# A gated cross-attention kernel: values, router products and biases placed elsewhere, output products one step later

### Which function is being tuned?

```python
x = x + tanh(g_xattn[0]) * L0_xattn(norm(x), ctx, ctx)   # q * (decaying sum over s of k*v)
x = x + tanh(g_ffn[0])   * L0_ffn(norm(x), ...)          # 8 experts, top 2, capacity 640, gelu gate
x = x + tanh(g_xattn[1]) * L1_xattn(norm(x), ctx, ctx, Wq, bq, Wk, bk, Wv, bv, mask)
x = x + tanh(g_ffn[1])   * L1_ffn(norm(x), gate_w, w1, w2)   # 8 experts, top 2, silu

def L1_xattn(query, key, value, ...):
    q, k, v = query @ Wq.T + bq, key @ Wk.T + bk, value @ Wv.T + bv
    qk = where(mask, -inf, q @ k.T / sqrt(256)) + causal
    return softmax(qk) @ v

def top_two(x, gate_w):                 # the router of L1_ffn
    w, sel = top_k(x @ gate_w.T, 2)
    return softmax(w), sel
```

### What does the change do?

Before the first expert, one context transposition, the value product of group 1 and two router products of the values (`value_gates`) change places; the value product is threaded between the first expert's transposes. Behind the experts, the last two context transposes go to two different PSUM banks, and the router products come ahead of the value products. Values of groups 2 and 3 are read from PSUM by VectorE, which adds their bias (before, ScalarE copied them and GpSimd added it). Group 0's expert rows are added by VectorE alone. In the steps, the output product of a group (`attended`) comes one step later, the next group's root and normalisation come earlier on ScalarE, and the row terms of the scores are read by VectorE ahead of the scores, under a semaphore of their own.

```diff

         def values_at(q):

-            return PB if q == NQ - 1 else PC
+            return PB if q == 2 else PC
+
+        def turned_at(q):
+
+            return PA if q == NQ - 1 else PB

         def rows_at(q):

@@ -316,7 +321,7 @@

         def vg_at(q):

-            return PA[:, q % 2, 0:QB * E]
+            return (PA, PD)[q // 2][:, q % 2, 0:QB * E]
...
             pool.wait_ge(gates_ready, 1)
-            value_bias(2)
-            share(0)
-            value_bias(3)
             for q in range(1, NQ):
                 share(q)
...
@@ -599,7 +601,7 @@

             def context_out(q):
                 act.wait_ge(evac_ready, EV1["cT", q])
-                act.activation(context_at(q), PB[:, :, :], ACT.Copy).then_inc(evac_done, 1)
...
@@ -645,7 +647,6 @@
             normalise1(2)
             normalise1(3)
             value_weights_out()
-            context_out(1)
...
             part_part(0)
             values_out(0)
+            context_out(1)
...
             act.activation(warm[:, 0:1], c("eps"), ACT.Gelu)
-            values_out(1)
             act.sem_inc(y0_evac, 2)
             for pair in range(PAIRS):
                 xt0(0, pair)
+                if pair == 1:
+                    values_out(1)
...
+            split1(win_in[1], 16, win_hi[1], piece_in)
             context_out(2)
             context_out(3)
-            split1(win_in[1], 16, win_hi[1], piece_in)
-            values_out(2)
...
             root(2, 0)
@@ -774,19 +775,21 @@
                 rows_turned(t)
                 if t >= 1:
                     exponents(t - 1)
+                if t + 1 < NQ:
+                    root(2, t + 1)
+                else:
+                    root(3, 0)
                 queries_out(t)
+                if t + 1 < NQ:
+                    normalise(2, t + 1, xn[:, 0])
+                else:
+                    last_norm(0)
                 if t >= 1:
                     shares_turned(t - 1)
-                if t + 1 < NQ:
-                    root(2, t + 1)
-                if t >= 2:
-                    root(3, t - 2)
-                if t + 1 < NQ:
-                    normalise(2, t + 1, xn[:, 0])
-                if t >= 2:
-                    last_norm(t - 2)
+            root(3, 1)
             exponents(NQ - 1)
             shares_turned(NQ - 1)
+            last_norm(1)
             for q in (NQ - 2, NQ - 1):
                 root(3, q)
                 last_norm(q)
...
                 win0(0, k)
+            value_gates(0)
             gates0()
+            value_gates(1)
...
                 dve.wait_ge(y_in[q], 32)
                 for k in range(K):
-                    for b in range(QB - 1):
+                    for b in range(QB - 1 if q else QB):
                         n = q * QB + b
                         ins = dve.scalar_tensor_tensor(xs[:, n, :], yk(q, k)[:, b, :],
                                                        gates[:, k * NB + n:k * NB + n + 1], xs[:, n, :],
                                                        ALU.mult, ALU.add)
                     link(ins)
-                dve.wait_ge(share_done, q + 1)
-
-            value_gates(0)
-            value_gates(1)
+                if q:
+                    dve.wait_ge(share_done, q)
+
             masks()
             split1(0, win_hi[1], win_lo[1], piece_in)
             value_gates(2)
             value_gates(3)
+
+            def values_joined(q):
+
+                dve.wait_ge(evac_ready, EV1["v", q])
+                dve.tensor_tensor(vv[:, q * QB:(q + 1) * QB, :],
+                                  flat(values_at(q)[:, :, :]).rearrange("p (b d) -> p b d", b=QB),
+                                  bvb[:, :].unsqueeze(1).broadcast_to([P, QB, D]), ALU.add).then_inc(v_ready, 1)
...
+            def row_terms(q):
+
+                dve.wait_ge(a_done, q + 1)
+                link(dve.tensor_scalar(att[:, q % 2, 4, :], logits[:, q * QB:(q + 1) * QB, E], row_term[:, 0:1], None,
+                                       ALU.add))
+                dve.sem_inc(row_read, 1)
+
             def highest(q):

                 dve.wait_ge(sc_done, q + 1)
                 of = att[:, q % 2]
-                link(dve.tensor_scalar(of[:, 4, :], logits[:, q * QB:(q + 1) * QB, E], row_term[:, 0:1], None, ALU.add))
...
             joined(0)
+            values_joined(2)
             coefs(2, 0)
             for t in range(NQ):
                 if t + 1 < NQ:
                     joined(t + 1)
                 if t >= 2:
+                    attended(t - 2)
+                if t + 1 < NQ:
+                    coefs(2, t + 1)
+                else:
+                    coefs(3, 0)
+                if t == 0:
+                    values_joined(3)
+                if t >= 2:
                     norm_stats(3, t - 2)
                     chosen(t - 2)
-                if t + 1 < NQ:
-                    coefs(2, t + 1)
-                if t >= 2:
-                    coefs(3, t - 2)
+                row_terms(t)
                 highest(t)
                 if t >= 1:
                     shares(t - 1)
                     mixed_logits(t - 1)
-                    attended(t - 1)
-            norm_stats(3, NQ - 2)
+            coefs(3, 1)
+            attended(NQ - 2)
             chosen(NQ - 2)
             shares(NQ - 1)
             mixed_logits(NQ - 1)
             chosen(NQ - 1)
             one_hots(1)
-            coefs(3, NQ - 2)
+            norm_stats(3, NQ - 2)
             attended(NQ - 1)
             norm_stats(3, NQ - 1)
+            coefs(3, NQ - 2)
...
-            def turn(src):
+            def turn(src, dst=PB):

                 for k in range(DC):
                     for b in range(QB):
-                        mm = pe.transpose(PB[:, k, b * P:(b + 1) * P], src[:, b, k * P:(k + 1) * P], ident)
...
                     pe.wait_ge(lg_used, NQ + max(q - 1, 0))
-                    pe.wait_ge(sc_ready, q)
+                    pe.wait_ge(vg_ready, NQ - 1)
+                    pe.wait_ge(row_read, q)
                 src = xT if layer else rows_at(q)
                 wide = E + layer
                 dst = PD[:, 0, q * QB * wide:(q + 1) * QB * wide] if layer else logits_at(q)
                 for b in range(QB):
                     mm = product(dst[:, b * wide:(b + 1) * wide], [src[:, k, b * P:(b + 1) * P] for k in range(DC)],
                                  [wg[:, layer, k, 0:wide] for k in range(DC)])
-                if layer == 0:
-                    mm.then_inc(lg_done, 1)
...
-            def values(q):
+            def values(q, tiles_now=range(QB)):

                 pe.wait_ge(evac_done, max(EV1["cT", q], EV1["v", 0] if q == 1 else 0))
                 cT = context_at(q)
-                for b in range(QB):
+                for b in tiles_now:
                     mm = product(values_at(q)[:, b // 2, (b % 2) * D:(b % 2 + 1) * D],
                                  [cT[:, k, b * P:(b + 1) * P] for k in range(DC)],
                                  [wqkv[:, 2, k, :] for k in range(DC)])
-                mm.then_inc(evac_ready, 1)
+                if QB - 1 in tiles_now:
+                    mm.then_inc(evac_ready, 1)
...
@@ -1496,8 +1520,10 @@
             pe.wait_ge(cb_ready, 1)
             ranks(0)
             values(0)
+            context(1)
             invert(0)
-            values(1)
+            value_gates(0)
+            value_gates(1)
...
-            def xt0(i, par, e, pair):
+            def xt0(i, par, e, pair, between=None):
                 if pair == 2:
                     pe.wait_ge(xt0_lo, e * PAIRS + 1)
                 for t in tiles_of(pair):
@@ -1517,7 +1543,10 @@
                     pe.wait_ge(g0_in[s], i * 16 + 16)
                     for k in range(DC):
                         mm = pe.transpose(bank0(pair)[:, t % 2, k, :], xg[:, s, k * P:(k + 1) * P], ident)
-                mm.then_inc(xt0_done, 1)
+                    if t == tiles_of(pair)[-1]:
+                        mm.then_inc(xt0_done, 1)
+                    if between is not None:
+                        between(t)
...
             for pair in range(PAIRS):
-                xt0(0, 0, 0, pair)
+                xt0(0, 0, 0, pair, between=lambda t: values(1, [t]) if t < QB else None)
+            pe.wait_ge(vg_ready, 2)
             pe.wait_ge(evac_done, EV1["v", 1])
...
             pe.wait_ge(hid0_used, E * STEPS0 + 2)
-            value_gates(0)
-            value_gates(1)
             context(2)
             context(3)
             value_gates(2)
+            value_gates(3)
             values(2)
-            value_gates(3)
             values(3)

             def rows_turned(t):
                 pe.wait_ge(xn_ready, XN[2, t])
                 if t == 0:
-                    pe.wait_ge(evac_done, EV1["v", NQ - 1])
...
```

More of the change, by code:

```diff
@@ L238, in xn3 @@
         def xn3(q):
-            return 0 if q == NQ - 2 else 1
+            return 1 - q % 2
         def yk(q, k):
@@ L255, in build @@
         v_ready = sem("v_ready")
```

(58 more changed lines are left out.)

### Where does the old version spend its time?

The page is one execution under the profiler, slowest core; times in us unless marked ns, Lnnn a source line. Parts: engine busy times, 40 slices in busy tenths (PEclk is TensorE's granted clock), DMA queues, the critical chain, the costliest instruction groups (busy, mean ns, idle before and its releaser), DMA issues.

```text
span 636.3 us, 12124 instructions
## 1 busy us (share of the span) xinstructions
PE 546.7 (86%) x3567; PEld 489.9 (77%) x3572; DVE 334.6 (53%) x829; ACT 317.1 (50%) x637; POOL 231.6 (36%) x262
## 2 busy tenths in 40 slices
PE   3798596999999999938887249999999999999991
PEld 1587396999999999825656138898899889899881
DVE  2878733665576652383656962545454544453530
ACT  3655433656576552334666513555554554554530
POOL 2300663355355533071000022454354444354441
PEclk9866798999999999678877559999999999999996
DMA  8934243254434533421021315344462545262221
GB/s 258 371 128 133 66 159 110 83 174 132 153 99 169 173 107 108 133 90 43 33 67 66 100 18 167 100 107 113 97 167 45 150 103 126 38 164 47 33 39 23
DMA packets 51727, 71.43 MB, mean 112 GB/s; under 512 B 7056, under 2 KB 43408, under 8 KB 51696
## 3 DMA queue, kind: packets, MB, share of 16 engines
q1 hardware_dynamic: 40752, 50.31, 24.3%
q0 software_dynamic: 10944, 20.76, 14.9%
HBM read 50.72 MB, written 20.33 MB: 112 GB/s over the span
## 4 chain that ended last, share of the span: by engine, by line
PE 70%; DVE 13%; issue 5%; ACT 4%; DMA 3%; SPq 1%; POOL 1%; DVEq 1%; ACTq 0%; POOLq 0%
PE PA L1507 24%; PE PD L1507 20%; PE PC L1507 8%; PE PC L1696 4%; PE PB L1366 3%; PE PB L1360 2%; PE PC L1366 2%; PE PA L1366 2%; DVE stats L874 2%; PE PB L1519 1%; DVE ys L1027 1%; PE PD L1366 1%; DVE xs L1160 1%; DVE wlo L1146 1%; DMA xg<-xn_rows,row_x 1%
## 5 line engine op out<-in xcount | busy, mean ns | idle before, releaser
L1507 PE MATMUL PD<-whi,hhi 128*128 128x256 f32 x420 | 122.9, 293 | 0.0
L1507 PE MATMUL PD<-wlo,hhi 128*128 128x256 f32 x420 | 118.7, 283 | 0.0
L1507 PE MATMUL PD<-whi,hlo 128*128 128x256 f32 x420 | 118.7, 283 | 0.0
L550 POOL DMA_INDIRECT out<-ys,row_o x35 | 55.8, 1595 | 107.0 <-DVE ys L1317 106.7
L1507 PEld LDWEIGHTS PD<-wlo,hhi 128*128 128x128 f32 x420 | 80.2, 191 | 0.0
L1507 PEld LDWEIGHTS PD<-whi,hlo 128*128 128x128 f32 x420 | 80.1, 191 | 0.0
L1507 PEld LDWEIGHTS PD<-whi,hhi 128*128 128x128 f32 x420 | 80.0, 190 | 0.1
L530 POOL DMA_INDIRECT xg<-xn_rows,row_x x38 | 39.1, 1030 | 96.8 <-DMA xn_rows<-gate_rows 80.1
L474 POOL DMA_INDIRECT xg<-xn_rows,row_x x45 | 44.8, 996 | 76.1 <-DVEq L1013 43.3
L832 ACT ACTIVATE hhi<-PC 128x512 fp32r<-128x512 f32 x70 | 38.0, 595 | 67.7 <-PE PC L1696 67.7
L827 ACT ACTIVATE xT<-PA 128x512 f32<-128x512 f32 x72 | 42.2, 598 | 50.0 <-PE PA L1507 49.7
(11 more groups left out here) (244 smaller groups left out, 1292.2 us busy)
## 6 DMA issues: line engine op xcount, KB each, us to landing
raw<-w SPq DMA_DIRECT2D x16, 1024.0 KB, 5.7
raw<-L_ffn_W_in SPq DMA_DIRECT2D x8, 1024.0 KB, 5.2
raw<-L_ffn_W_out SPq DMA_DIRECT2D x8, 512.0 KB, 3.6
y_rows<-ys SPq DMA_DIRECT2D x8, 512.0 KB, 8.1
xn_rows<-xn SPq DMA_DIRECT2D x8, 512.0 KB, 3.4
xs<-x SPq DMA_DIRECT2D x4, 512.0 KB, 6.9
cx<-ctx SPq DMA_DIRECT2D x4, 512.0 KB, 7.7
ys<-y_rows SPq DMA_DIRECT2D x4, 512.0 KB, 4.3
```

Source lines behind the costliest of these rows:

```text
L550: pool.indirect_dma_start(out, bass.IndirectOffsetOnAxis(ap=row_o[:, j:j + 1], axis=0), ys[:, j % 2, :], None, compute_op=ALU.add).then_in ...
L1507: mm = pe.matmul(dst, a[k], b[k], start=(first and k == 0 and a is lhs_hi and b is rhs_hi), stop=(last and k == n - 1 and a is lhs_lo))
```

### How long did it take before?

| | before |
|---|---|
| median of three executions | 636.62 us (635.83 to 637.90) |
| the profiled execution: its own time, its span | 638.16 us, 636.3 us |
| mean granted clock of TensorE, of full speed | 0.895 |
| busy share of the span: PE, PEld, DVE, ACT, POOL | 86%, 77%, 53%, 50%, 36% |
| PE busy in 109 to 250 us (first experts) | 139.99 of 141.00 us, clock 0.98 |
| PE busy in 250 to 285 us (values, joining) | 24.33 of 35.00 us, clock 0.69 |
| PE busy in 285 to 310 us (attention) | 21.85 of 25.00 us, clock 0.88 |
| PE busy in 325 to 341 us (attention) | 14.14 of 16.00 us, clock 0.79 |
| PE busy in 341 to 364 us (end of it) | 7.49 of 23.00 us, clock 0.52 |
| PE busy in 400 to 636 us (second experts) | 220.98 of 236.00 us, clock 0.98 |

### Faster or slower?

The edit saved 3.4% of the run time.

The changed kernel takes 615.40 us (median of four executions, 614.27 to 616.63) against 637.26 us before: a ratio of 0.9657, 95% interval 0.9627 to 0.9688. The forecast was 616 us, range 607 to 626.

The account below looks back on a forecast made before the run. The prediction took the kernel as bound by TensorE inside the expert stages, unchanged, with savings in the attention stage between them: 636.6 - 11.5 (start) - 9 (steps) = about 616 us, range 607 to 626 us.

Parts of the forecast that it names:

- The start: Start of the attention stage: VectorE free near 260 us, first row transpose at 271 to 272 us, 11.5 us saved.
- The steps: Attention stage's four steps: earlier root and moved output product shorten each from 14.0 to about 11.8 us, 9 us saved.
- What was counted as zero: Kernel's opening, where products only change places, counted as zero; closing VectorE chain after the last step keeps its work.
- The other side: VectorE delays highest scores, steps grow to 17.5 us; threaded values delay first expert 3 us: about 642 us; slower 0.03.

### Why was the prediction right?

**The main cause.** The kernel became 21.9 us faster because the attention stage starts its rows earlier and goes round shorter steps. With the start of the stage alone put back (router products, copies, biases and the share of group 0) the kernel took 627.45 us, 12.1 us more than the changed one; with the steps alone put back it took 624.08 us, 8.7 us more. The two make 20.8 us of the 21.9 us.

**The start: right, and its term too small.** The prediction let VectorE begin group 0's rows near 260 us and put the first row transpose at 271 to 272 us, 11.5 us saved. VectorE began at 260.75 us and the transpose came at 269.97 us; counted from the end of the experts the start is 13.5 us shorter. What was sized too small is the chain from VectorE's first addition to the transpose: it went from 12.5 us to 9.2 us, where the prediction's times leave 11 to 12 us. It read five additions in 5.01 us; the kernel before made six in 7.49 us, and the changed one makes eight in 3.38 us, while the bias took back 0.8 us.

Two parts of the start were separated. Putting only the value router products back cost 7.3 us by medians; the difference to the whole start, 4.7 us, is what ScalarE's copies, the single context bank and GpSimd's bias and share cost together, if the parts add up; these were not put back one by one. Between the profiled executions the same split is 5.2 and 7.0 us, so it is uncertain by about 2 us. With the router products put back and TensorE kept busy ahead of the steps, the clock was nearly that of the changed kernel, and the first row transpose came 7.4 us later: the order of the products makes VectorE late, as the prediction said.

The additions of VectorE took longer the more GpSimd worked beside them: 1.25 us each with GpSimd at biases and rows throughout (six in 7.49 us), 0.59 us with GpSimd beside the first of them (eight in 4.69 us, router products put back), 0.42 us with hardly any overlap (eight in 3.38 us). The Trainium skill, page "SBUF — State Buffer", section "Who interferes with whom", says that a VectorE instruction with two SBUF inputs contends with a GpSimd instruction that reads SBUF, because the two engines share a port pair; the trace agrees in kind, at 1.25 us against 0.42 us for one addition.

**The steps: the size nearly right, partly by luck.** The prediction took 2.2 us off each of four steps, 9 us, from the root's place on ScalarE and from the output product that fills a wait. The trace shows 3.9, 2.2, 2.2 and 3.4 us, 11.5 us in all; one of the three output products that stood inside these steps (1.89 us) now stands behind them. Of the 11.5 us, 3.0 us remain when the steps are put back: they come from the start, because TensorE is no longer idle for 9.33 us ahead of the first step, and its first query product takes 3.70 us and not 6.11 us. The prediction had no term for the granted clock. The order itself is worth 8.7 us in time (7.3 us between the profiled spans), near the forecast, but it doesn't split as forecast: the output product put back alone cost 3.0 us (not clear of the noise), and ScalarE's order put back alone 12.9 us, more than putting back the whole steps. The three engines' orders hang together: in VectorE's new queue the row terms, for which TensorE waits, stand behind work that needs the early root. With ScalarE's order alone put back, VectorE idled 3.52 us for the root in the third step and TensorE 4.63 us for the row terms. VectorE's new order and the new wait for the row terms were not put back alone.

**What was counted as zero.** The way to the end of the experts became 0.6 us longer. This looks like a balance: in the three kernels with all router products behind the experts again the experts ended at 248.5 to 249.1 us, in the four with two of them in the opening at 250.6 to 252.2 us, so their place there seems to cost about 2 us; one profile of each shows no more. The end of the stage became 1.4 us longer. The trace puts this on the third group's norm statistics (1.41 and 0.38 us on VectorE), which moved from ahead of the last group's choices to behind them, into the way of the slot maps; this was not put back alone. So the two savings came 4.5 us larger in the trace than forecast (13.5 for 11.5, 11.5 for 9), and the two zeros took back 2.0 us. Part of the closeness of 615.40 us to the forecast of 616 us is this cancellation.

**The other side did not happen.** The prediction's way to end slower was that VectorE holds up the steps and that the values threaded between the first expert's transposes delay that expert by 3 us. VectorE does hold up a step, by 1.97 us at the end of the third, where TensorE waits for the row terms; but all four steps became shorter. The first expert's first product came at 80.74 us and not at 78.46 us; in the other kernels with the same threading it came from 76.41 to 81.86 us, so no delay by the threading is shown.

### What carries over to other kernels?

When a chain goes round several in-order engines, find for each engine the instruction that the chain really needs next and what stands ahead of it in that queue; small products that release another engine go ahead of large ones that release nobody yet. Change the orders of all engines in the chain together: one engine's order put back cost 12.9 us here, all of them 8.7 us. Look at the products behind an idle stretch of TensorE as well: with the router products put back, 7.36 us of idling went with a first step of 13.25 us instead of 9.4 us. Filling the gap gave that step back, but no time beyond the intervals (622.72 and 621.29 us).

### What did the hardware show?

Behind a long idle stretch ahead of the steps, TensorE's first products were slow in every profile of this case that has one. Where it idled 7.36 to 9.33 us ahead of the first row transpose (the kernel before, the start put back, the router products put back), the first query product took 6.11, 5.86 and 6.64 us; in the five kernels where it idled at most 1.72 us, it took 3.70 us. With the router products put back the stretch of the first step had a mean granted clock of 0.67, and with products added in the gap 1.00. The Trainium skill, page "TensorE: Matmul & The Clock Gate", section "What's actually happening", says that the throttled state is the default and that activity releases it; the first step after idling agrees: query product 6.64 us, and 3.70 us with a busy engine ahead.

The opening of the stage is less regular. The first value product took 5.48 to 6.65 us in seven of the eight profiles, and 3.70 us in the kernel with the router products put back. With products added behind them, the same instructions had a granted clock of 0.56 against 0.89 between 250.5 and 266 us, and that value product took 6.56 us; the times of the two kernels do not differ beyond their intervals. One pair of profiles can't tell whether the added products had a part in this or whether the low stretch falls elsewhere from one execution to the next.
